# Cross-attention by convolution and a quantised feed-forward layer on one core: 288 columns a convolution instead of 320, and a new order of the work on all engines

## The chip, the core and the metric

The kernel runs on one NeuronCore of a Trainium2 chip. The core has five queues of instructions that run side by side and wait for each other by semaphores: TensorE (PE in the rows; its weight loads are PEld), VectorE (DVE), ScalarE (ACT), GpSimd (POOL) and SyncE (SP), which here issues all DMAs. The metric is the time of one execution in microseconds (us); lower is better.

## The reference, cut to what matters

```python
# x, ctx: (8, 256, 512); 32 heads of 8 rows; ssm_kernel (32, 512), D (32,)
q = layernorm(x)
kv = einsum('bhil,bhjl->bijhl', ctx_heads, ctx_heads)      # all 8x8 products of rows of one head
y  = causal_convolution(kv, ssm_kernel) + kv * D           # along the 512 positions, by FFT in the reference
x  = x + einsum('bijhl,bhil->bjhl', y, q_heads)
# feed-forward: rows are quantised to integers, weights to their signs times mean(|w|)
h = gelu(bit_linear(layernorm(x), w1, b1, 512))            # 512 -> 2048
x = x + bit_linear(h, w2, b2, 2048)                        # 2048 -> 512
# bit_linear: rms norm, scale = 127 / max|x|, round, product with sign(w), rescale, + b
```

## The kernel before, in words

The 256 rows are cut into 16 tiles of 16 rows (two heads) times 8 batches, 128 lines in all. The kernel is one software pipeline over tiles, written by hand: `iteration` for a tile t works on four tiles at once. It prepares tile t+1 (`prepare`: loads, first layer norm, `turn_c`, `turn_q`, the products of rows), convolves tile t (`convolve`), runs the residual, the second layer norm and the first product of tile t-1 (`first`), and the quantisation and second product of tile t-2 (`second`). In the code these tiles are `nxt`, `now`, `one` and `two_`. Two iterations at the start (0 and 1) also bring in the weights, iterations 4 to 13 are a hardware loop, and `drain` ends the last two tiles. Each engine has its own `iteration`, and runs its instructions strictly in that order; so the order in these functions, with the semaphores, is the whole schedule.

- Convolution (L490): the 512 positions are four blocks of 128. Block lb sums lb+1 products of a banded 128x128 matrix (`band`) with the products of rows (`prod`), in float32, into the PSUM bank `ps_y[lb]`. So a head has 1+2+3+4 = 10 products, each of which the trace shows as two matmuls, 20 a head and 40 a tile. Of the 8x8 pairs of rows only those at distances 4, 1, 2, 3 and 0 are convolved, in five groups of 64 columns: 320 columns (`NPR`). The group of distance 4 holds each of its pairs twice, 32 columns apart.
- VectorE multiplies each block with the queries (`multiply_q`, L1077 and L1081, two instructions a block, from PSUM into `z`), and adds the terms up in two folding steps (`fold`, L1092 and L1093; for head 0 also `fold_second_step`, L1100). POOL does the second step of head 1 (L956) and the last two sums of both heads (L960, L964) into `attn_t`.
- TensorE turns `attn_t` (`turn_attention`, L503) through the bank `ps_t`, which `turn_c` and `turn_q` use too; VectorE adds the input (`residual`, L1109), takes the statistics and the largest value; ScalarE centres and rounds (L739, L764); TensorE turns the rounded tokens (L509) and a small tile of bias factors (L510) in one group, VectorE places them (L1174), ScalarE places the factors (L773).
- `first_product` (L534, L538) writes four chunks alternately into two banks `ps_f`; ScalarE applies gelu and squares. The largest value and the sum of squares of a line give the scale of its second quantisation; ScalarE rounds (L817, L829), two transposing DMAs turn the integers into `gq_t`, and `second_product` (L550) uses them. ScalarE scales the result (L783, `scale_output`), POOL adds the residual (L984, `output`).

On TensorE the order of one iteration before is `turn_c`, convolution of head 0, `turn_attention`, convolution of head 1, first half of the second product, `turn_q`, more of the second product, tokens and factors, its last two matmuls, `first_product`.

## Time and profile before

| | |
|---|---|
| median of 3 runs (lowest to highest) | 380.47 us (380.38 to 381.39) |
| profiled execution: its own time, its span | 383.06 us, 381.3 us |
| busy share of the span: PE, DVE, ACT, POOL | 91%, 78%, 71%, 54% |
| mean granted TensorE clock | 0.981 |

The profiled execution gives durations; its own time lies 1.76 us above its span, and 2.59 us above the median of the runs. The page's slices show three stretches: a start of some 60 us in which the weights are loaded, a long even stretch in which TensorE is busy 90% or more of each slice, and an end of some 40 us in which the last tiles run out.

### The profile page before, as it was taken

The page shows a single profiled execution, that of the slowest core. Times are in us where ns is not written, and L with a number is a line of the kernel's source. Part 1 is how long each engine was busy: PE and PEld are TensorE (multiplying, and loading weights), DVE is VectorE, ACT ScalarE, POOL GpSimd, SP SyncE. Part 2 cuts the span into 40 slices and gives each one's busy share as a digit, 9 for nine tenths or more (in the row PEclk, how much of TensorE's full clock was granted, in tenths as well). Part 3 has the DMA queues.
Part 4 walks back from the last instruction along what each step waited for, and adds up shares of the span by engine and source line. Part 5 has one row for each costly group of instructions (what it writes and reads, how often), then busy time and mean ns, then how long its engine had stood idle before and what let it go on. Part 6 is the DMA issues. An engine that isn't in the chain of part 4 may idle for free. (4 is left out here: it accounts for less than half of the span.)

```text
span 381.3 us, 6450 instructions
## 1 busy us (share of the span) xinstructions
PE 347.2 (91%) x1650; PEld 212.7 (56%) x1650; DVE 297.5 (78%) x811; ACT 271.4 (71%) x527; POOL 206.2 (54%) x235
## 2 busy tenths in 40 slices
PE   1697888999999999999999999999999999998385
PEld 0475564657474656656564747565665656573142
DVE  4699967878778796978787877879687878787662
ACT  3696877778685858687776868595868877766461
POOL 5601814748474646657484847465665749447210
PEclk9998989999999999999999999999999999999799
DMA  6779852443517090716244261809081615031002
GB/s 184 254 250 328 238 146 84 80 114 78 146 40 182 3 217 3 181 39 142 78 97 123 58 162 27 193 0 220 0 187 34 141 52 101 11 77 34 1 0 55
DMA packets 47586, 41.56 MB, mean 109 GB/s; under 512 B 32009, under 2 KB 32009, under 8 KB 47570
## 3 DMA queue, kind: packets, MB, share of 16 engines
q1 hardware_dynamic: 47570, 41.37, 42.6%
q8 instruction: 7, 0.11, 0.1%
q14 instruction: 9, 0.07, 0.1%
HBM read 29.73 MB, written 4.29 MB: 89 GB/s over the span
## 5 line engine op out<-in xcount | busy, mean ns | idle before, releaser
L490 PE MATMUL ps_y<-prod,band 128*128 128x320 f32 x640 | 184.2, 442 | 1.3 <-DMA band<-kern_reversed 1.3
L490 PEld LDWEIGHTS ps_y<-prod,band 128*128 128x128 f32 x640 | 121.0, 194 | 47.7 <-issue 2.2
L933 POOL TENSOR_TENSOR prod<-c_ext 128x1024 f32<-128x1024 f32 x31 | 72.7, 2365 | 2.7 <-ACT c_ext L705 2.7
L534 PE MATMUL ps_f<-w1s,xq_t 128*128 128x512 bf16 x240 | 61.8, 380 | 4.6 <-DVE xq_t L1174 4.3
L1181 DVE TENSOR_REDUCE gmaxs<-g 128x1 f32<-128x512 f32 x60 | 41.0, 685 | 29.5 <-ACT g L792 29.5
L1077 DVE TENSOR_TENSOR z<-ps_y,q_ext 128x256 f32<-128x256 f32 x128 | 53.3, 417 | 4.2 <-PE ps_y L490 3.3
L550 PE MATMUL ps_f<-w2s,gq_t 128*128 128x512 bf16 x224 | 55.1, 379 | 0.0
L1081 DVE TENSOR_TENSOR z<-ps_y,q_ext 128x256 f32<-128x256 f32 x128 | 53.2, 416 | 0.5
L960 POOL TENSOR_TENSOR folded_head<-folded_head 128x96 f32<-128x96 f32 x31 | 12.1, 389 | 66.7 <-DVE folded_head L1100 65.4
L817 ACT ACTIVATE g<-g,rounder,to_int 128x1024 f32<-128x1024 f32 x29 | 35.8, 1234 | 14.5 <-DVE to_int L1151 14.5
L792 ACT ACTIVATE g<-ps_f,unit 128x512 f32<-128x512 f32 x60 | 41.3, 688 | 5.7 <-PE ps_f L538 5.7
L534 PEld LDWEIGHTS ps_f<-w1s,xq_t 128*128 128x128 bf16 x240 | 21.1, 97 | 38.0 <-issue 9.3
L956 POOL TENSOR_TENSOR folded_head<-folded_head 128x352 f32<-128x352 f32 (+1 forms) x30 | 24.3, 830 | 26.2 <-DVE folded_head L1093 26.2
L801 ACT ACTIVATE w_dump<-g 128x512 bf16<-128x512 f32 x60 | 37.3, 625 | 0.0
L773 ACT ACTIVATE xq_t<-ps_b 128x128 bf16<-128x128 bf16 x16 | 4.4, 277 | 39.8 <-PE ps_b L510 37.7
L550 PEld LDWEIGHTS ps_f<-w2s,gq_t 128*128 128x128 bf16 x224 | 20.6, 98 | 21.7 <-issue 2.2
L829 ACT ACTIVATE gq<-g 128x1024 bf16<-128x1024 int16 x28 | 29.6, 1057 | 1.7
L990 POOL TENSOR_TENSOR gsum<-gsum,inner_eps 128x1 f32<-128x1 f32 x16 | 3.0, 190 | 49.9 <-DVE gsum L1189 49.9
L1092 DVE TENSOR_TENSOR folded_head<-z 128x704 f32<-128x704 f32 x31 | 27.6, 890 | 0.0
L964 POOL TENSOR_TENSOR attn_t<-folded_head 128x256 f32<-128x256 f32 x31 | 23.0, 743 | 2.8 <-POOL folded_head L960 0.8
L538 PE MATMUL ps_f<-bias_rows,xq_t 128*128 128x512 bf16 x60 | 22.7, 379 | 0.0
L1109 DVE TENSOR_TENSOR x<-ps_t,x_res 128x512 f32<-128x512 f32 x16 | 11.1, 691 | 13.9 <-PE ps_t L503 13.9
(138 smaller groups left out, 511.1 us busy)
## 6 DMA issues: line engine op xcount, KB each, us to landing
band<-kern_reversed SPq DMA_DIRECT2D x32, 256.0 KB, 4.4
c_in<-in_ctx SPq DMA_DIRECT2D x16, 256.0 KB, 4.8
x_in<-in_x SPq DMA_DIRECT2D x16, 256.0 KB, 3.8
g<-in_L_ffn_w SPq DMA_DIRECT2D x8, 512.0 KB, 5.7
x_res<-in_x SPq DMA_DIRECT2D x16, 256.0 KB, 3.7
out<-y_out SPq DMA_DIRECT2D x16, 256.0 KB, 3.0
y_out<-in_L_ffn_w SPq DMA_DIRECT2D x4, 512.0 KB, 6.7
gq_t<-in_L_ffn_w SPq DMA_DIRECT2D x4, 512.0 KB, 6.1
```

Source lines behind the costliest of these rows:

```text
L490: last = nc.tensor.matmul(ps_y[lb][:, 0:NPR], band[p][:, head, at:at + P], prod[p][:, mb, head, :], start=(mb == 0), stop=(mb == lb))
L534: nc.tensor.matmul(bank[:], xq_t[:, kb, :], w1s[:, kb, n * L:(n + 1) * L], start=(kb == 0), stop=False)
L550: last = nc.tensor.matmul(bank[:], gq_t[:, kb, :], w2s[:, kb, :], start=(kb == 0), stop=(kb == KB - 1))
L792: nc.scalar.activation(g[:, n * L:(n + 1) * L], bank[:], ACT.Gelu, scale=unit1[p][:]).then_inc(g_ready, 1)
L801: nc.scalar.activation(square_dump[:, n % 2], g[:, n * L:(n + 1) * L], ACT.Square, accum_out=gsums[p][:, n:n + 1]).then_inc(squares_ready, 1)
L817: nc.scalar.activation(part, part, ACT.Identity, bias=rounder[:], scale=to_int2[p][:]).then_inc(rounded, 1)
L829: nc.scalar.activation(gq[:, at], g_halves[:, at], ACT.Copy, bias=-OFFSET).then_inc(gq_ready, 1)
L933: pe_.tensor_tensor(*products_of(p, half), ALU.mult).then_inc(prod_ready[half], 1)
L1077: v.tensor_tensor(view(z, at, [[CH8, HALF], [1, CH8]]), view(ps_y[lb], 0, [[CH8, HALF], [1, CH8]]), view(q_ext[p], q_at, [[B, HALF], [1, C ...
L1081: v.tensor_tensor(view(z, at + HALF * CH8, [[ROW + B, HALF], [1, CH8]]), view(ps_y[lb], CH8, [[CH8, HALF], [1, CH8]]), view(q_ext[p], q_at ...
L1092: v.tensor_tensor(*second, ALU.add).then_inc(fold_step, 1)
L1181: v.tensor_reduce(gmaxs[p][:, n:n + 1], g[:, n * L:(n + 1) * L], AX.X, ALU.max, apply_absolute_value=True).then_inc(gmaxs_ready, 1)
```

## The change

- The convolution leaves out the first 32 of the 320 columns (`SKIP`); the products with q read the remaining half of the first group twice.
- `multiply_q` now takes two blocks at once, in three instructions (three groups; the halved group, read twice; the second set of slots). Blocks 2 and 3 are convolved and multiplied first (`turn` 0), blocks 0 and 1 after them (`turn` 1).
- TensorE's order in a tile becomes: `turn_attention`, blocks 2 and 3 of head 0, `turn_c`, blocks 0 and 1, blocks 2 and 3 of head 1, `turn_tokens`, blocks 0 and 1, `turn_factors`, `turn_q`, `first_product`, `second_product` in one piece.
- The output moves from ScalarE and POOL to one VectorE instruction, an iteration later and early in it. The bias factors move from ScalarE to POOL, their turning becomes a step of its own. POOL now does the second folding step of both heads.
- ScalarE centres and makes q ahead of `place_c`, rounds the tokens inside the second quantisation, and signs the first weights ahead of the first `place_q`. SyncE loads the first weights and the second tile behind the store of the convolution kernel, and in the loop issues the residual and the store ahead of the transposing DMAs. The drain has the same parts in an order that follows from this.

```diff
     NPR = (HALF + 1) * CH8
+
+    SKIP = HALF * B
...
-        ps_y = [stack.enter_context(nc.psum_tensor(f"ps_y{i}", [P, L], F32)) for i in range(LB)]
+        ps_y_all = stack.enter_context(nc.psum_tensor("ps_y", [P, LB * L], F32))
+        ps_y = [ps_y_all[:, lb * L:(lb + 1) * L] for lb in range(LB)]
...
-            load_x_and_c(0, 1, False)
-            load_weights(range(0, 1))
+            sp.dma_start(b1_cols[:], b1.rearrange("(p n) -> p n", p=P)).then_inc(b1_in, 16)
             sp.wait_ge(kern_step, 2)
             sp.dma_start(kern_dram[:], kern_rev[:]).then_inc(kern_stored, 16)
-            load_weights(range(1, 2))
+            load_weights(range(0, 1))
+            load_x_and_c(0, 1, False)
             sp.wait_ge(kern_stored, 16)
             load_band(0, 0, False)
+            load_weights(range(1, 2))
...
+                    if lb % 2 == 0 and (head == 1 or not (isinstance(j, int) and t == 0)):
+                        pe.wait_ge(z_ready, LB * t + 2 * head + (0 if lb == 2 else 1) - 1)
                     for mb in range(lb + 1):
                         at = (LB - 1 - (lb - mb)) * P
-                        last = nc.tensor.matmul(ps_y[lb][:, 0:NPR], band[p][:, head, at:at + P],
-                                                prod[p][:, mb, head, :], start=(mb == 0), stop=(mb == lb))
+                        last = nc.tensor.matmul(ps_y[lb][:, SKIP:NPR], band[p][:, head, at:at + P],
+                                                prod[p][:, mb, head, SKIP:], start=(mb == 0), stop=(mb == lb))
...
-                bank = ps_f[p]
+                bank = ps_f[1 - p]
                 if blocks[0] == 0:
                     pe.wait_ge(gq_t_in[0], 16 * (t + 1))
-                    pe.wait_ge(g_ready, NCH * t + 3)
+                    pe.wait_ge(g_ready, NCH * (t + 1) + 3)
...
                 if start == 1:
                     total_weights()
...
-            place_c(0, 0)
-            square_c(0, 0, False)
-            make_q(0, 0)
-            place_q(0, 0, False)
...
+            place_c(0, 0)
+            square_c(0, 0, False)
+            make_q(0, 0)
+            sign_weights(range(0, 1))
+            place_q(0, 0, False)
...
+                if first and start != 1:
+                    centre(*one)
+                    if prepare:
+                        make_q(*nxt)
                 if prepare:
                     place_c(*nxt)
                     square_c(*nxt, first)
...
                 if second:
                     round_g(*two_, 0)
+                if first:
+                    round_tokens(*one)
+                if second:
                     quantise_g(*two_, 0, start != 2)
...
                 if first:
-                    bias_factors(*one, second)
-                    round_tokens(*one)
                     place_factors(*one, second)
-                if second:
-                    scale_output(*two_, start > 3)
...
                     pool.wait_ge(folded_ready, 2 * t + head + 1)
-                if head == 1:
                     for into, other in fold_folded(head):
                         pe_.tensor_tensor(into, into, other, ALU.add).then_inc(sum_step, 1)
...
+                v.tensor_tensor(view(z, at + CH8, [[ZS, 2], [CH8, HALF - 1], [1, CH8]]),
+                                view(ps_y_all, y_at + CH8, [[L, 2], [CH8, HALF - 1], [1, CH8]]),
+                                view(q_ext[p], q_at + B, [[2 * EXT, 2], [B, HALF - 1], [1, CH8]]), ALU.mult)
+                v.tensor_tensor(view(z, at, [[ZS, 2], [SKIP, 2], [1, SKIP]]),
+                                view(ps_y_all, y_at + SKIP, [[L, 2], [0, 2], [1, SKIP]]),
+                                view(q_ext[p], q_at, [[2 * EXT, 2], [SKIP, 2], [1, SKIP]]), ALU.mult)
+                v.tensor_tensor(view(z, at + HALF * CH8, [[ZS, 2], [ROW + B, HALF], [1, CH8]]),
+                                view(ps_y_all, y_at + CH8, [[L, 2], [CH8, HALF], [1, CH8]]),
+                                view(q_ext[p], q_at + HALF * B, [[2 * EXT, 2], [0, HALF], [1, CH8]]),
+                                ALU.mult).then_inc(z_ready, 1)
...
+            def output(j, p, reuse):
+
+                t = 2 * j + p
+                dve.wait_ge(second_ready, t + 1)
+                dve.wait_ge(x1_b2_ready, t + 1)
+                dve.wait_ge(unit2_ready, t + 1)
+                if reuse:
+                    dve.wait_ge(stored[p], 16 * j)
+                v.scalar_tensor_tensor(y_out[p], ps_f[1 - p][:], unit2[p][:], x1_b2[p][:],
+                                       ALU.mult, ALU.add).then_inc(y_ready, 1)
...
+                residual(*one, start > 2)
+                combine_squares(*two_)
+                stats2(*one)
+                if prepare:
+                    make_shift1(*nxt, True)
+                variance2(*one)
+                if start != 2:
+                    output(*before(j, p, 3)[:2], start > 4)
+                largest_of_g(*two_)
+                scale_g(*two_)
+                multiply_q(*now, 0, 0)
+                largest_centred(*one)
+                largest_of_tokens(*one)
+                scale_tokens(*one)
+                multiply_q(*now, 0, 1)
```

How the instructions stand on the engines in one tile of the even stretch follows, before and now. The line numbers of the rows now are those of the changed kernel.

TensorE, one whole tile before, from `turn_c` to the first chunk of the first product (w1s); ps_t, ps_y, ps_f and ps_b are banks of PSUM:

```order
L462 MATMUL ps_t<-ident,c_in 128x128 x4
L490 MATMUL ps_y<-prod,band 128x320 x10
L503 MATMUL ps_t<-ident,attn_t 128x128 x4
L490 MATMUL ps_y<-prod,band 128x320 x10
L550 MATMUL ps_f<-w2s,gq_t 128x512 x8
L473 MATMUL ps_t<-ident,q_rev 128x128 x4
L550 MATMUL ps_f<-w2s,gq_t 128x512 x6
L509 MATMUL ps_b<-ident_bf,cent 128x128 x4
L510 MATMUL ps_b<-ident_bf,factors 128x128
L550 MATMUL ps_f<-w2s,gq_t 128x512 x2
L534 MATMUL ps_f<-w1s,xq_t 128x512 x4
L538 MATMUL ps_f<-bias_rows,xq_t 128x512
```

The same engine now, from `turn_attention` on:

```order
L508 MATMUL ps_t<-ident,attn_t 128x128 x4
L497 MATMUL ps_y<-prod,band 128x288 x7
L468 MATMUL ps_t<-ident,c_in 128x128 x4
L497 MATMUL ps_y<-prod,band 128x288 x10
L514 MATMUL ps_b<-ident_bf,cent 128x128 x4
L497 MATMUL ps_y<-prod,band 128x288 x3
L518 MATMUL ps_b<-ident_bf,factors 128x128
L479 MATMUL ps_t<-ident,q_rev 128x128 x4
L546 MATMUL ps_f<-w1s,xq_t 128x512 x4
L550 MATMUL ps_f<-bias_rows,xq_t 128x512
```

Three more pairs of w1s rows follow in both; now the 16 matmuls with w2s come behind them in one row. The turn of attn_t went from the middle of the convolution to the head of the tile, the tokens (cent) from ahead of the first product into head 1, and the second product from ahead of the first product to behind it.

VectorE before, late in a tile, from the third block of head 1 to the placing of the tokens (xq_t) ahead of the folds of head 1:

```order
L1077 TENSOR_TENSOR z<-ps_y,q_ext 128x256
L1081 TENSOR_TENSOR z<-ps_y,q_ext 128x4x64
L1092 TENSOR_TENSOR folded_head<-z 128x4x176
L1093 TENSOR_TENSOR folded_head<-z 128x4x128
L1100 TENSOR_TENSOR folded_head<-folded_head 128x4x88
L1100 TENSOR_TENSOR folded_head<-folded_head 128x4x64
L1077 TENSOR_TENSOR z<-ps_y,q_ext 128x256
L1081 TENSOR_TENSOR z<-ps_y,q_ext 128x4x64
L1174 TENSOR_SCALAR xq_t<-ps_b 128x512
```

VectorE now, from the second turn of head 0 to the end of its fold; folded_head is what the folds write:

```order
L1081 TENSOR_TENSOR z<-ps_y,q_ext 128x2x192
L1084 TENSOR_TENSOR z<-ps_y,q_ext 128x2x64
L1087 TENSOR_TENSOR z<-ps_y,q_ext 128x2x4x64
L1099 TENSOR_TENSOR folded_head<-z 128x4x176
L1174 TENSOR_SCALAR xq_t<-ps_b 128x512
L1101 TENSOR_TENSOR folded_head<-z 128x4x128
```

Two more groups of the three products (head 1) and the two folds of head 1 follow. The second folding step of head 0 (the two rows folded_head from folded_head) is gone from this engine, and the placing of the tokens stands inside the fold of head 0.

POOL before, the end of one tile's work, from the output to the last sum of head 1:

```order
L984 TENSOR_TENSOR y_out<-y_out,x_b 128x512
L925 TENSOR_TENSOR rstd<-var,minus_half 128x1
L933 TENSOR_TENSOR prod<-c_ext 128x4x256 x2
L969 TENSOR_TENSOR norm<-var,minus_half 128x1
L978 TENSOR_TENSOR x_b<-x,b_all 128x512
L960 TENSOR_TENSOR folded_head<-folded_head 128x4x24
L964 TENSOR_TENSOR attn_t<-folded_head 128x4x64
L956 TENSOR_TENSOR folded_head<-folded_head 128x4x88
L956 TENSOR_TENSOR folded_head<-folded_head 128x4x64
L960 TENSOR_TENSOR folded_head<-folded_head 128x4x24
L964 TENSOR_TENSOR attn_t<-folded_head 128x4x64
```

POOL now, from the sum with b2 on:

```order
L964 TENSOR_TENSOR x_b<-x,b_all 128x512
L920 TENSOR_TENSOR prod<-c_ext 128x4x256
L977 TENSOR_TENSOR factors<-per_unit,ones 128x3
L979 TENSOR_TENSOR per_unit<-per_unit,factors 128x1
L977 TENSOR_TENSOR factors<-per_unit,ones 128x3
L979 TENSOR_TENSOR per_unit<-per_unit,factors 128x1
L983 TENSOR_TENSOR factors<-per_unit,ones 128x3
L920 TENSOR_TENSOR prod<-c_ext 128x4x256
L942 TENSOR_TENSOR folded_head<-folded_head 128x4x88
L942 TENSOR_TENSOR folded_head<-folded_head 128x4x64
L946 TENSOR_TENSOR folded_head<-folded_head 128x4x24
L950 TENSOR_TENSOR attn_t<-folded_head 128x4x64
```

The output is gone, the five instructions of the bias factors stand between the two products of rows, and the fold of folded_head that stood once now stands for head 0 as well; the same four rows follow for head 1.

## Rows read from the trace of the kernel before

**Rows 1.** Six even tiles: us, busy us (instructions) PE, PEld, DVE, ACT, POOL, PE clock, DMA.

```profile
203.98:327.66 123.68, 122.28 (x559) 74.73 (x559) 100.01 (x289) 93.42 (x186) 76.38 (x84) 1.00 0.40 92
```

**Rows 2.** Timeline of PE, one tile: start us, duration us, engine, line, what.

```profile
203.98 1.03 PE L534 MATMUL ps_f<-w1s,xq_t 128*128 128x512 bf16 x4 [0.26 <-DVE xq_t L1174]
...
208.35 0.60 PE L462 MATMUL ps_t<-ident,c_in 128*128 128x128 f32 x4
208.78 5.55 PE L490 MATMUL ps_y<-prod,band 128*128 128x320 f32 x20
214.17 0.60 PE L503 MATMUL ps_t<-ident,attn_t 128*128 128x128 f32 x4
...
223.73 0.59 PE L550 MATMUL ps_f<-w2s,gq_t 128*128 128x512 bf16 x2
224.59 0.39 PE L534 MATMUL ps_f<-w1s,xq_t 128*128 128x512 bf16 x1 [0.26 <-DVE xq_t L1174]
```

**Rows 3.** Groups by line and form, same six tiles: count, busy us, mean ns.

```profile
L933 POOL TENSOR_TENSOR prod<-c_ext 128x1024 f32<-128x1024 f32 x12 | 28.1, 2365 | 0.0
L1077 DVE TENSOR_TENSOR z<-ps_y,q_ext 128x256 f32<-128x256 f32 x48 | 20.0, 416 | 0.4
L1092 DVE TENSOR_TENSOR folded_head<-z 128x704 f32<-128x704 f32 x13 | 11.5, 881 | 0.0
L1093 DVE TENSOR_TENSOR folded_head<-z 128x512 f32<-128x512 f32 x12 | 8.2, 684 | 0.0
```

**Rows 4.** Timeline of DVE: two neighbouring products with q in the even stretch.

```profile
213.19 0.42 DVE L1077 TENSOR_TENSOR z<-ps_y,q_ext 128x256 f32<-128x256 f32 x1
...
213.52 0.41 DVE L1081 TENSOR_TENSOR z<-ps_y,q_ext 128x256 f32<-128x256 f32 x1
```

**Rows 5.** Timeline at the end, PE and DVE: attention turned to tokens scaled.

```profile
351.87 0.66 PE L503 MATMUL ps_t<-ident,attn_t 128*128 128x128 f32 x4 [1.17 <-DVE attn_t L1409]
...
352.56 0.69 DVE L1109 TENSOR_TENSOR x<-ps_t,x_res 128x512 f32<-128x512 f32 x1 [0.15 <-PE ps_t L503]
...
354.37 0.48 DVE L1416 TENSOR_SCALAR cent<-x,mv 128x512 f32<-128x512 f32 x1
...
354.88 0.69 DVE L1133 TENSOR_REDUCE cmax<-cent 128x1 f32<-128x512 f32 x1
...
356.30 0.20 DVE L1146 TENSOR_SCALAR unit<-biggest,w_mean 128x1 f32<-128x1 f32 x1
```

**Rows 6.** Timeline of POOL: second fold and sums of head 1, even stretch.

```profile
329.08 1.62 POOL L956 TENSOR_TENSOR folded_head<-folded_head 128x352 f32<-128x352 f32 x2 [1.74 <-DVE folded_head L1093]
...
331.25 0.72 POOL L964 TENSOR_TENSOR attn_t<-folded_head 128x256 f32<-128x256 f32 x1
```

**Rows 7.** Timeline at the end: DVE and POOL adding at the same time.

```profile
347.41 1.25 POOL L964 TENSOR_TENSOR attn_t<-folded_head 128x256 f32<-128x256 f32 x1
...
348.00 1.21 DVE L1093 TENSOR_TENSOR folded_head<-z 128x512 f32<-128x512 f32 x1
```

**Rows 8.** Timeline of PE: the weights' total and the first chunk, iteration 1.

```profile
49.23 3.44 PE L490 MATMUL ps_y<-prod,band 128*128 128x320 f32 x6
52.46 0.41 PE L573 MATMUL ps_f<-abs_sum,ones 128*128 128x2 f32 x2
...
59.36 1.02 PE L534 MATMUL ps_f<-w1s,xq_t 128*128 128x512 bf16 x4 [1.64 <-DVE xq_t L1174]
```

**Rows 9.** Timeline of PE and DVE: iteration 15, its tokens, the last output.

```profile
332.10 1.24 PE L490 MATMUL ps_y<-prod,band 128*128 128x320 f32 x4
...
358.40 0.61 PE L509 MATMUL ps_b<-ident_bf,cent 128*128 128x128 bf16 x4 [4.79 <-ACT cent L764]
...
377.22 0.75 DVE L1211 SCALAR_TENSOR_TENSOR y_out<-ps_f,unit,x_b 128x512 f32<-128x512 f32 x1 [3.14 <-PE ps_f L684]
```

**Rows 10.** Busy time by engine in two stretches of the start (columns as above).

```profile
34.00:35.20 1.20, 0.21 (x2) 0.00 (x0) 1.20 (x4) 0.87 (x2) 0.00 (x0) 1.00 1.04 404
...
37.00:39.00 2.00, 2.00 (x6) 1.03 (x4) 2.00 (x4) 2.00 (x3) 0.23 (x1) 0.50 1.03 422
```

More of the change, by code:

```diff
@@ L406, in iteration @@
                     load_band(*before(j, p, -1)[:2])
+                    load_residual(*before(j, p, -1)[:2])
+                if second and not start:
+                    store(*before(j, p, 3)[:2])
+                if second:
+                    wait_for_gq(*before(j, p, 2)[:2], 0, not start)
+                if further:
+                    load_x(j + 1, p)
+                if second:
+                    turn_g(0)
+                    wait_for_gq(*before(j, p, 2)[:2], 1, not start)
                 if further:
@@ L626, in iteration, with first_product_last @@
                     pe.wait_ge(w_mean_ready, 1)
[L627 to L630 removed]
+                if first:
+                    first_product(*one, second, second and start != 2)
+                if second and prepare:
+                    second_product(*two_, range(0, KB))
+            def first_product_last(chunks):
                 for n in chunks:
@@ L1087, in fold @@
+            def fold(j, p, head, reuse, parts=range(2)):
                 t = 2 * j + p
-                dve.wait_ge(z_ready, 2 * LB * t + (head + 1) * LB)
-                if reuse:
-                    dve.wait_ge(attn_ready, 2 * t + head - 1)
                 second, first = fold_rows(head)
-                v.tensor_tensor(*second, ALU.add).then_inc(fold_step, 1)
-                last = v.tensor_tensor(*first, ALU.add)
-                last.then_inc(fold_step if head == 0 else folded_ready, 1)
@@ L1096, in fold_second_step @@
-            def fold_second_step(j, p):
-                for step, (into, other) in enumerate(fold_folded(0)):
-                    dve.wait_ge(fold_step, 3 * (2 * j + p) + 1 + step)
-                    last = v.tensor_tensor(into, into, other, ALU.add)
-                last.then_inc(folded_ready, 1)
+                if 0 in parts:
+                    dve.wait_ge(z_ready, LB * t + 2 * head + 2)
+                    if reuse:
+                        dve.wait_ge(attn_ready, 2 * t + head - 1)
+                    v.tensor_tensor(*second, ALU.add)
@@ L1103, in residual @@
+                if 1 in parts:
+                    v.tensor_tensor(*first, ALU.add).then_inc(folded_ready, 1)
             def residual(j, p, reuse):
@@ L1330, in iteration @@
                     largest_centred(*one)
-                if first and start != 1:
-                    residual(*one, start > 2)
-                if start == 1:
                     mean_of_weights()
-                if convolve and start != 1:
-                    multiply_q(*now, 0, range(3, LB), parts=range(0, 1))
-                if first and start != 1:
-                    stats2(*one)
-                if convolve and start != 1:
-                    multiply_q(*now, 0, range(3, LB), parts=range(1, 2), first=first)
@@ L1373, in iteration @@
-                if first:
-                    place_tokens(*one, second)
-                if start == 0:
-                    place_weights(range(8, 10))
-                if convolve:
-                    fold(*now, 1, start > 0)
-                if first and prepare:
+                    make_shift1(*nxt, False)
+                    largest_of_tokens(*one)
+                    scale_tokens(*one)
+                    multiply_q(*now, 1, 0)
+                    fold(*now, 0, True)
+                    multiply_q(*now, 1, 1)
@@ L1380, in iteration @@
+                place_tokens(*one, True)
+                if prepare:
+                    fold(*now, 0, True, range(1, 2))
+                multiply_q(*now, 1, 0)
+                multiply_q(*now, 1, 1)
+                fold(*now, 1, True)
+                if prepare:
                     largest_g(*one, range(0, 3))
```

408 lines of the change are left out of this document (183 added, 225 removed).

## The prediction

> **What bounds the kernel now.** I read the table of busy time by stretch first. In six whole tiles of the even stretch TensorE is busy 122.28 of 123.68 us, with the clock granted in full; VectorE 100.01, ScalarE 93.42, POOL 76.38 [rows 1]. That is 20.61 us a tile, of which the engines work 20.4, 16.7, 15.6 and 12.7. So TensorE sets the pace, and a tile gets shorter by what leaves TensorE, as long as no chain through the other engines becomes longer than a tile. Next I read one tile of TensorE from start to start, since ends are modelled [rows 2]: first product 4.37 (203.98 to 208.35, 20 matmuls), turning c 0.43, ten convolution products 5.39 (208.78 to 214.17), turning the attention 0.43, ten more 5.39, and from there to 224.59 the rest, 4.60. One wait is left: the last two matmuls of the second product start at 223.73 and take 0.43 at 0.216 each, so they end at 224.16, and the first product starts at 224.59. The row names VectorE placing the tokens as its cause. So 0.43 us a tile is waiting, all else is work.
>
> The program has three parts: iterations 0 and 1 until about 63.7 (first chunk at 59.36 [rows 8] and 4.37 of first product), thirteen iterations 2 to 14, and iteration 15 with the drain from about 331.9 to 381.3 [rows 9]; (331.9 - 63.7)/13 is 20.63.
>
> **The change on TensorE.** A convolution matmul of 320 columns takes 5.39/20 = 0.2695 us. The four 128-column turns of c take 0.43, so 0.1075 each [rows 2]: both are 0.84 ns a column, so there is no fixed part. 32 columns less give 27 ns, times 40 is 1.08 us a tile. Were a fixed part hidden there, the gain would be less, at worst nothing; the two rows agree so closely that I take it whole. The number of weight loads stays. The tokens are now turned inside head 1, and between that and the first product stand 6 convolution matmuls, the factors and the turn of q, 1.46 + 0.43 = 1.9 us. Placing the tokens is one VectorE pass over 512 elements from PSUM, at most the 0.69 of the residual [rows 5], so the wait of 0.43 goes. Splitting the factors off and joining the second product add no instruction. TensorE then needs 20.61 - 1.08 - 0.43 = 19.10 a tile.
>
> **What could be late instead.** The attention is now turned first, so its chain must close within a tile. I count from the start of that turn (0). VectorE's residual starts 0.69 later, and its mean and variance are out 1.81 after that [rows 5], 2.5; the shift of the next tile and the sum of squares about 0.1, 2.6; the new output on VectorE 0.75 less an overlap of about 0.08 [rows 9], 3.3; four small scale instructions 0.7 (like those from 355.57, the end of cmax, to 356.30 [rows 5]), 4.0. Blocks 2 and 3 are convolved by 0.43 + 14 x 0.2425 + 0.25 = 4.08. So both sides are there together.
>
> The three new multiplications are not in the trace. 256 elements take 416 ns [rows 3] and 512 elements 690 (the residual, [rows 5]), so about 1.07 ns an element. Neighbours start 0.33 apart where one takes 0.42 [rows 4], so a start costs about 0.06. 384 + 128 + 512 elements are 1.10, with three starts 1.27 us; without any overlap, at 0.14 a start, it is 1.52, the upper bound. Then: products 5.35, largest value to unit 1.62 (354.88 to 356.50 [rows 5]) 6.97, products 8.24, first fold of head 0 0.88 [rows 3] 9.1, tokens (TensorE has turned them at 9.1 + 0.5) 10.0, second fold 0.68 10.7, products of head 1 2.54, 13.2, folds 1.57, 14.8. POOL's second fold and sums take 2.89 (329.08 to 331.97 [rows 6]) and a hand-over of 0.1: 17.8, while TensorE is ready for the next turn at 19.10. So 1.3 us to spare.
>
> That is the lower bound. At the end of the program VectorE's fold and POOL's sum meet: the fold of 512 elements took 1.21 instead of 0.684, POOL's sum 1.25 instead of 0.72 [rows 3, 6, 7]. Beside the products with q POOL's large product keeps its 2365 ns [rows 3]. Before, POOL waited while VectorE folded; now its products of rows and its sums of head 0 run then. With the second fold of head 0 and both folds of head 1 lengthened so (0.5 and 0.8), the chain closes at 19.1: no time to spare, no time lost. I take the lengthened sum, since the program now puts these additions side by side, and 19.2 a tile.
>
> The Trainium skill ("GPSIMD Engine Reference", section "Key points") says that POOL shares its SBUF interfaces with VectorE and collides with VectorE instructions that have two SBUF inputs. The rows above agree: folds have two, the products with q one. By that rule the chain closes at 19.1, without it at 17.8; the bound by TensorE hardly moves.
>
> The bias factors on POOL: five instructions on one or three elements, bounded by 0 and by 0.72 each (the sum of 256 elements [rows 6]), so 3.6 at most. They begin when VectorE has scaled the tokens (7.0) and a product of 2.37 is done (begun at about 5.4, so 7.8); at the 0.3 that I take they end at 9.3, and TensorE wants them at 10.8; at the upper bound at 11.4, which costs 0.6. POOL's whole load is 12.7 and 1.6 for head 0 and 1.5 here, 15.8 without counting off the output: below 19.1. ScalarE loses work. SyncE's store and residual come ahead of the transposing DMAs, but wait only for things that VectorE has done by 3.3; the integers need a scale that is out at 4.0 and two passes of ScalarE behind it: hidden.
>
> **Start and end.** The total of the weights now stands behind 14 convolution matmuls instead of 6 [rows 8]. Six took 3.2 there, half speed; eight more cost 1.9 to 4. From the total to the first chunk it was 6.9; now VectorE has ten small instructions in a row there (1.6), two groups of products and a fold (1.27 + 1.57 + 1.27) and the tokens, 6.1. I take 1.1 later; the first weights signed ahead of the first q bring 0.6 (0 to 2). In iteration 2 no second product yet covers the last gelu, so VectorE's residual is 2 us late, of which the convolution covers all but 0.9. Together 1.4 us lost, -2 to +4.
>
> In iteration 15 TensorE used 26.5 us until it turned tile 15's tokens (331.9 to 358.40 [rows 9]). Now: convolution and tokens 10.5, first product until 14.9, half the second product until 16.6 while VectorE and POOL finish the attention (15.5), turn, residual at 17.3, scale 3.7 later (352.56 to 356.30 [rows 5]), rounding on ScalarE and the hand-over 1.0 (a pass over 512 elements, 0.69 on VectorE): 22.0. That is 4.5 less; the factors no longer stand ahead of the rounding and of the last first product: 4.7, bounds 3 and 6.
>
> **The sum.** 63.7 + 1.4 = 65.1; 13 x 19.2 = 249.6 gives 314.7; 49.4 - 4.7 = 44.7 gives a span of 359.4. Plus 1.76 is 361.2 for a profiled execution (before 383.06), less 2.59 is **358.6** as a median (before 380.47). The likeliest case itself reaches from 355 to 362.
>
> **The rivals.**
> *The attention chain sets the pace.* If the products do not overlap (+0.25, four times) on top of the lengthened folds, the chain closes at 20.1 and every tile takes that: 13 x 0.9 = 11.7 more, 370. For it: nothing is to spare in the lengthened sum. Against it: 1.3 is to spare in the other, and neighbours did overlap [rows 4]. At half of it, 364.
> *TensorE falls out of step with its clock: slower.* Place: the turn of the attention at the head of each tile, behind which all of TensorE queues. After a stretch in which TensorE worked 0.21 of 1.20 us, the next convolution ran at a granted clock of 0.50, that is 1.2 instead of 2.4 GHz [rows 10]; six matmuls took 3.2 to 3.4 instead of 1.6. If the attention came 1 us late in each tile (chain at 20.1) and this followed each time, a tile would take 20.1 + 1.7 = 21.8, 1.2 more than now: 13 x 1.2 = 15.6, with the terms of start and end 393 or, if the wait is larger, more. It decides from a chain of about 20.1 on. Against it: one wait of 0.43 a tile went with a full clock through the even stretch. The Trainium skill ("TensorE: Matmul & The Clock Gate", section "HAM oscillation — how this bites in real kernels") describes such a swing with waits longer than these; by that page the time would stay at 370.
> *The columns were hidden anyway.* If weight loads and not columns set the convolution, only 0.43 a tile and the end would be gained: 13 x 0.43 + 4.7 - 1.4 = 8.9, 371.6. Against it: the 128-column turns run at the same rate a column with the same loads.
> *The start gains.* If the loads and signs start 3 us earlier and nothing is late in iteration 2, 354.
>
> **How the numbers follow.** TensorE's own pace 0.62 (358.6); the chain 0.22 (364 to 370); hidden columns 0.05; the start 0.06; the clock 0.04; no change within 0.3% (about what a measurement of this kernel can tell) 0.01. The range from 354 to 368 holds the first and the start and most of the chain, about 0.82. Faster 0.95, same 0.01, slower 0.04.
>
> **What would show it.** Convolution matmuls 243 ns apart; no idle time of TensorE ahead of the first product; the turn of the attention less than 0.2 us late; folds beside POOL's sums lengthened to about 1.2; a tile of 19.1 to 19.3. It is wrong if TensorE idles in each tile ahead of the attention or of head 1, or if the clock falls there.

## The result and the profile after

The changed kernel takes 378.60 us, the median of 8 runs (376.20 to 379.23). The kernel before, run beside it, takes 380.82 (380.38 to 382.05, 8 runs). The ratio is 0.9921, with a 95% interval of 0.9894 to 0.9948: 0.8% faster, a gain that is clear of the scatter but under 2%, and 2.2 us instead of the 21.9 of the prediction. The profiled execution has a time of its own of 378.88 and a span of 377.1. Medians and ranges below leave out executions more than 1.5% above the fastest of their kernel: one of 389.01 us with 320 columns (with it the median is the 386.7 that an expectation names) and one of 365.04 us of the fastest version.

The table of busy time by stretch, over five whole tiles of the even stretch of the changed kernel (columns as in [rows 1]):

```profile
111.05:212.07 101.02, 96.89 (x460) 62.14 (x465) 94.35 (x215) 69.50 (x125) 74.25 (x100) 1.00 0.44 104
```

A tile takes 101.02/5 = 20.20 us; it was 20.61 [rows 1]. TensorE is no longer busy throughout: 4.1 us of the five tiles are idle, 0.83 a tile. VectorE's busy time rose from 16.7 to 18.9 a tile, though the only new work that it got is the output, 0.75 [rows 9], and the second folding step of head 0 left it. The timeline of PE over one tile of the changed kernel shows where TensorE waits:

```profile
191.77 0.65 PE L508 MATMUL ps_t<-ident,attn_t 128*128 128x128 f32 x4 [0.79 <-POOL attn_t L950]
192.31 3.66 PE L497 MATMUL ps_y<-prod,band 128*128 128x288 f32 x14
195.81 0.60 PE L468 MATMUL ps_t<-ident,c_in 128*128 128x128 f32 x4
196.25 5.02 PE L497 MATMUL ps_y<-prod,band 128*128 128x288 f32 x20
201.10 0.39 PE L514 MATMUL ps_b<-ident_bf,cent 128*128 128x128 bf16 x4
...
207.65 3.62 PE L562 MATMUL ps_f<-w2s,gq_t 128*128 128x512 bf16 x16
212.07 0.66 PE L508 MATMUL ps_t<-ident,attn_t 128*128 128x128 f32 x4 [0.81 <-POOL attn_t L950]
```

The 20 convolution matmuls from 196.25 to 201.10 take 4.85, 243 ns each as forecast (270 in [rows 2]), and nothing waits ahead of the first product. But the attention comes 0.8 late. The timelines of DVE and POOL in the same tile show why:

```profile
197.30 0.68 DVE L1133 TENSOR_REDUCE cmax<-cent 128x1 f32<-128x512 f32 x1
197.48 2.36 POOL L920 TENSOR_TENSOR prod<-c_ext 128x1024 f32<-128x1024 f32 x1 [0.57 <-ACT c_ext L722]
...
200.31 0.89 DVE L1099 TENSOR_TENSOR folded_head<-z 128x704 f32<-128x704 f32 x1
200.34 0.91 POOL L977 TENSOR_TENSOR factors<-per_unit,ones 128x3 bf16<-128x3 f32 x1
...
201.75 2.36 POOL L920 TENSOR_TENSOR prod<-c_ext 128x1024 f32<-128x1024 f32 x1
201.96 2.70 DVE L1101 TENSOR_TENSOR folded_head<-z 128x512 f32<-128x512 f32 x1
204.58 0.55 DVE L1081 TENSOR_TENSOR z<-ps_y,q_ext 128x384 f32<-128x384 f32 x1
...
209.14 1.61 POOL L942 TENSOR_TENSOR folded_head<-folded_head 128x352 f32<-128x352 f32 x2 [1.43 <-DVE folded_head L1101]
...
211.29 0.73 POOL L950 TENSOR_TENSOR attn_t<-folded_head 128x256 f32<-128x256 f32 x1
```

VectorE's second fold of head 0 took 0.68 before [rows 3]. Here it starts 0.21 after POOL's product of rows and ends at 204.66, 0.55 after that product (204.11): about as long as it takes alone. It was not slowed, it was held until POOL's instruction was over. The same holds the other way: a POOL instruction on three elements, 0.20 elsewhere, takes 0.91 beside the fold of 200.31, and ends as that fold does. POOL's product keeps its 2.36. The groups of the even stretch say that this is no single case (mean in ns in the last column before the idle time):

```profile
L1101 DVE TENSOR_TENSOR folded_head<-z 128x512 f32<-128x512 f32 x22 | 37.3, 1694 | 0.0
L1099 DVE TENSOR_TENSOR folded_head<-z 128x704 f32<-128x704 f32 x22 | 23.0, 1046 | 1.7
```

Half of the 22 folds of 512 elements are head 0's and take 2.51 to 2.78, the others are head 1's and take 0.68: the mean is 1.69 ([rows 3]: 0.684). The start, in the timeline of PE (it answers to [rows 8]):

```profile
50.73 1.03 PE L578 MATMUL ps_f<-ident_bf,x_b 128*128 128x128 bf16 x8 [3.00 <-ACT x_b L825]
51.56 6.20 PE L497 MATMUL ps_y<-prod,band 128*128 128x288 f32 x14
57.59 0.28 PE L585 MATMUL ps_f<-abs_sum,ones 128*128 128x2 f32 x2
...
63.59 0.26 PE L518 MATMUL ps_b<-ident_bf,factors 128*128 128x128 bf16 x1 [3.20 <-DVE xq_t L1174]
...
70.11 0.60 PE L508 MATMUL ps_t<-ident,attn_t 128*128 128x128 f32 x4
```

The weights' total comes at 57.59 instead of 52.46, and iteration 2 begins at 70.11 instead of 63.7. The second product of iteration 14 ends at 332.1, where I let iteration 15 begin (its attention is turned at 332.89, behind a wait of 0.63). So 377.1 is 70.1 + 13 x 20.15 + 45.0, where the prediction had 65.1 + 13 x 19.2 + 44.7: 5.0 of the miss lie in the start, 12.4 in the even stretch, 0.3 at the end. The other 2.3 are the step from a profiled execution to a median: 2.59 before, 0.28 here.

### The profile page after: what moved, and what is told of

Its sections match the earlier page's. It is cut to its first block, busy times and chain, and to the rows that moved or that the text cites. A ratio compares the mean times of both kernels' runs of the same rounds, so it can differ in the third digit from the quotient of the medians.

```text
span 377.1 us, 6324 instructions
## 1 busy us (share of the span) xinstructions
PE 332.4 (88%) x1633; PEld 214.3 (57%) x1650; DVE 322.7 (86%) x731; ACT 245.4 (65%) x433; POOL 241.5 (64%) x332
## 4 chain that ended last, share of the span: by engine, by line
POOL 35%; PE 30%; issue 14%; DVE 11%; ACT 4%; DMA 4%; POOLq 1%; SPq 0%; DVEq 0%; ACTq 0%
PE ps_y L497 20%; POOL prod L920 11%; POOL folded_head L942 10%; POOL attn_t L950 5%; POOL factors L977 3%; POOL folded_head L946 3%; PE ps_t L508 2%; PE ps_t L468 2%; PE ps_f L700 2%; DVE z L1087 2%; POOL per_unit L979 2%; PE ps_f L546 2%; DMA gq_t<-in_L_ffn_w 1%; DVE z L1081 1%; DMA g<-in_L_ffn_w 1%
## 5 line engine op out<-in xcount | busy, mean ns | idle before, releaser
L497 PE MATMUL ps_y<-prod,band 128*128 128x288 f32 x640 | 170.7, 418 | 1.1 <-DVE z L1087 1.1
L942 POOL TENSOR_TENSOR folded_head<-folded_head 128x352 f32<-128x352 f32 (+1 forms) x60 | 49.1, 841 | 43.0 <-DVE folded_head L1101 43.0
L756 ACT ACTIVATE cent<-x,neg_mean 128x512 f32<-128x512 f32 x15 | 10.8, 721 | 65.0 <-DVE neg_mean L1126 65.0
L562 PE MATMUL ps_f<-w2s,gq_t 128*128 128x512 bf16 x224 | 50.8, 379 | 0.0
L1101 DVE TENSOR_TENSOR folded_head<-z 128x512 f32<-128x512 f32 x31 | 46.4, 1496 | 0.0
L1087 DVE TENSOR_TENSOR z<-ps_y,q_ext 128x512 f32<-128x512 f32 x64 | 43.5, 679 | 0.0
L1081 DVE TENSOR_TENSOR z<-ps_y,q_ext 128x384 f32<-128x384 f32 x64 | 35.1, 549 | 5.8 <-PE ps_y L497 5.6
L1099 DVE TENSOR_TENSOR folded_head<-z 128x704 f32<-128x704 f32 x31 | 32.5, 1050 | 1.9
L964 POOL TENSOR_TENSOR x_b<-x,b_all 128x512 f32<-128x512 f32 x16 | 20.4, 1278 | 5.2 <-DVE y_out L1204 3.7
L722 ACT ACTIVATE c_ext<-ps_t 128x512 f32<-128x512 f32 (+1 forms) x32 | 13.9, 487 | 11.0 <-PE ps_t L468 11.0
```

The costliest lines, as they stand in the source:

```text
L497: last = nc.tensor.matmul(ps_y[lb][:, SKIP:NPR], band[p][:, head, at:at + P], prod[p][:, mb, head, SKIP:], start=(mb == 0), stop=(mb == lb))
L562: last = nc.tensor.matmul(bank[:], gq_t[:, kb, :], w2s[:, kb, :], start=(kb == 0), stop=(kb == KB - 1))
L942: pe_.tensor_tensor(into, into, other, ALU.add).then_inc(sum_step, 1)
L1081: v.tensor_tensor(view(z, at + CH8, [[ZS, 2], [CH8, HALF - 1], [1, CH8]]), view(ps_y_all, y_at + CH8, [[L, 2], [CH8, HALF - 1], [1, CH8]]) ...
L1087: v.tensor_tensor(view(z, at + HALF * CH8, [[ZS, 2], [ROW + B, HALF], [1, CH8]]), view(ps_y_all, y_at + CH8, [[L, 2], [CH8, HALF], [1, CH8]]),
L1101: v.tensor_tensor(*first, ALU.add).then_inc(folded_ready, 1)
```

## The experiments

Theory A: VectorE's additions of two SBUF operands and POOL's instructions exclude each other, so the fold waits for all of POOL's product, and the attention chain, 1.5 us longer by it, sets the tile. Its rivals: the fold is slow for another reason, the two engines share a rate, or VectorE's load sets the pace. The start is a case of its own. All times of a tile below are turn of attention to turn of attention, iteration 2 to 15, over 13; counted so, the changed kernel has 20.21 (the 20.15 above and in the expectations stops ahead of iteration 15's wait).

**The fold early.** Both folds of head 0 ahead of the tokens:

```diff
                 multiply_q(*now, 0, 1)
                 if prepare:
-                    fold(*now, 0, True, range(0, 1))
+                    fold(*now, 0, True)
                 place_tokens(*one, True)
-                if prepare:
-                    fold(*now, 0, True, range(1, 2))
```

> In the even stretch of the changed kernel VectorE's second fold of head 0 (128x512) takes 2.70 us instead of 0.68, beside POOL's product of rows (2.36). Here both folds of head 0 stand ahead of the tokens, so the second one is over before POOL begins that product. Theory A, an addition of two SBUF operands on VectorE is held until POOL's instruction ends: the fold takes about 0.7, VectorE is 2 us earlier at head 1, POOL's bias factors are held by the folds instead and end 0.7 later, its product is 202.5 to 204.9, its sums follow until about 211.0, and a tile takes 19.3 to 19.6 instead of 20.15; 14 tiles give 367 to 370 us. Theory B, the fold is slow for another reason (VectorE's own queue, transfers) or VectorE's load of 18.75 in 20 sets the pace: 377 to 380, and the fold stays over 2 us.

Measured: 369.49 us (368.76 to 370.07), a tile of 19.41. Timeline of DVE, POOL and PE:

```profile
197.40 0.68 DVE L1101 TENSOR_TENSOR folded_head<-z 128x512 f32<-128x512 f32 x1
197.62 0.52 POOL L979 TENSOR_TENSOR per_unit<-per_unit,factors 128x1 f32<-128x1 f32 x1
...
198.37 2.36 POOL L920 TENSOR_TENSOR prod<-c_ext 128x1024 f32<-128x1024 f32 x1
...
199.00 0.68 DVE L1087 TENSOR_TENSOR z<-ps_y,q_ext 128x512 f32<-128x512 f32 x1
...
200.68 2.27 POOL L942 TENSOR_TENSOR folded_head<-folded_head 128x352 f32<-128x352 f32 x2
...
200.97 1.39 DVE L1099 TENSOR_TENSOR folded_head<-z 128x704 f32<-128x704 f32 x1
202.29 1.21 DVE L1101 TENSOR_TENSOR folded_head<-z 128x512 f32<-128x512 f32 x1
...
206.76 0.72 POOL L950 TENSOR_TENSOR attn_t<-folded_head 128x256 f32<-128x256 f32 x1
207.53 0.66 PE L508 MATMUL ps_t<-ident,attn_t 128*128 128x128 f32 x4
```

The fold is back at 0.68, and 9.1 us are gained (8.9 if each kernel is set against the kernel before run beside it), as theory A expected. The folds now hold two small instructions of POOL instead (0.52 for 0.19 here), and TensorE turns the attention right behind POOL's last sum (207.48). The products with q, with one operand in PSUM, now lie beside POOL's product and keep 0.68: what is held is not VectorE as such. The early folds move the meeting, they don't end it: head 1's folds now lie beside POOL's sums of head 0 and take 1.39 and 1.21, where they take 0.89 and 0.68 alone, and the sums take 2.27 instead of 1.62.

**POOL's second product in four pieces,** from iteration 2 on. The fold still meets it:

```diff
+                if half == 1 and pieces > 1:
+                    for k in range(pieces):
+                        last = pe_.tensor_tensor(*products_of(p, half, k), ALU.mult)
+                    last.then_inc(prod_ready[half], 1)
+                    return
                 pe_.tensor_tensor(*products_of(p, half), ALU.mult).then_inc(prod_ready[half], 1)
...
-                    multiply_c(*nxt, 1)
+                    multiply_c(*nxt, 1, pieces=4)
```

> POOL's second product of rows is cut into four instructions of 256 elements (about 0.65 to 0.75 each) from iteration 2 on; nothing else changes, so the fold still meets it. Theory A (held until the POOL instruction in progress ends): the fold takes 0.7 to 1.4 us instead of 2.70, the next quarter on POOL is held by the fold, the four together last about 3.3, and a tile takes 19.3 to 19.7: 367 to 371 us. Theory B (the two engines share the memory's ports at a lower rate while both work): POOL is busy without a gap as before, the fold still takes 2.4 us or more, and the time is 377 to 381.

Measured: 377.26 us (375.08 to 377.92), a tile of 20.01. Timeline of DVE and POOL:

```profile
201.95 3.24 POOL L927 TENSOR_TENSOR prod<-c_ext 128x256 f32<-128x256 f32 x4
202.15 1.08 DVE L1111 TENSOR_TENSOR folded_head<-z 128x512 f32<-128x512 f32 x1
...
205.15 2.26 POOL L952 TENSOR_TENSOR folded_head<-folded_head 128x352 f32<-128x352 f32 x2
...
209.05 1.62 POOL L952 TENSOR_TENSOR folded_head<-folded_head 128x352 f32<-128x352 f32 x2
```

On the mechanism theory A is right: the fold takes 1.08, so it waits for one quarter only, although POOL has work without a gap; for a shared rate 2.4 or more was expected. On the time it is wrong. Counted from the turn of the attention (191.96 here, 191.77 in the changed kernel), VectorE began head 1 at 11.2 instead of 12.8. But POOL's product ended at 13.2 instead of 12.3, and its sums of head 0 then met VectorE's folds of head 1 and took 2.26 instead of 1.62. So the sums of head 1 start at 17.1 instead of 17.4, and that is all the gain: the hold had moved from VectorE to POOL. That also speaks against VectorE's load as what sets the pace: its fold is 1.6 us shorter here, and a tile only 0.2.

**The hold put elsewhere.** On top of the early folds, POOL's order is changed and VectorE's is not:

```diff
                     multiply_c(*nxt, 0, first)
+                if prepare and start >= 2:
+                    multiply_c(*nxt, 1)
                 if first:
                     bias_factors(*one, second)
-                if prepare and start >= 2:
-                    multiply_c(*nxt, 1)
```

> Early folds, and on POOL the second product of rows ahead of the bias factors. Nothing changes on VectorE, but POOL's product (2.36) now begins about 0.5 before VectorE's first fold of head 0 (128x704). Theory A (an addition with two SBUF operands is held until POOL's instruction ends): that fold takes about 2.4 us instead of 0.89 and the second one 0.7; the factors come about 0.8 late for TensorE, and a tile takes 19.8 to 20.3: 374 to 380 us. Theory B (it is the second fold, its place or its operands that is slow): the first fold stays at 0.9, and only the late factors count, 370 to 376.

Measured: 390.92 us (390.75 to 391.22), a tile of 21.06, slower than the kernel before (ratio 1.0255, 1.0229 to 1.0281). Timeline of POOL, DVE and PE:

```profile
182.87 4.68 POOL L920 TENSOR_TENSOR prod<-c_ext 128x1024 f32<-128x1024 f32 x2 [0.62 <-ACT c_ext L722]
...
185.67 2.63 DVE L1099 TENSOR_TENSOR folded_head<-z 128x704 f32<-128x704 f32 x1
187.50 0.85 POOL L977 TENSOR_TENSOR factors<-per_unit,ones 128x3 bf16<-128x3 f32 x1
188.22 0.68 DVE L1101 TENSOR_TENSOR folded_head<-z 128x512 f32<-128x512 f32 x1
...
189.82 0.23 PE L518 MATMUL ps_b<-ident_bf,factors 128*128 128x128 bf16 x1 [1.44 <-POOL factors L983]
```

Now the first fold is held (2.63 instead of 0.89) and the second is not: it is the meeting that counts, not which fold. The time was beyond the range expected. The factors came 1.44 late, not 0.8, since two of their small instructions were held by the folds in turn, and TensorE waits for them in each tile.

**320 columns again,** in the changed kernel and with the early folds:

```diff
-                        last = nc.tensor.matmul(ps_y[lb][:, SKIP:NPR], band[p][:, head, at:at + P],
-                                                prod[p][:, mb, head, SKIP:], start=(mb == 0), stop=(mb == lb))
+                        last = nc.tensor.matmul(ps_y[lb][:, 0:NPR], band[p][:, head, at:at + P],
+                                                prod[p][:, mb, head, :], start=(mb == 0), stop=(mb == lb))
```

> The convolution of the changed kernel computes 320 columns again (the first 32 are not read). If in the changed kernel the attention chain sets the pace, TensorE's 1.08 us more a tile mostly fill its wait of 0.8 there: about 0.3 to 0.4 a tile more (20.45 to 20.55) and 2 to 3 in the first two iterations, 383 to 386 us. If TensorE set the pace, 16 tiles of 1.08 would be added: 394 to 396.

> Both folds of head 0 ahead of the tokens (as in the run with the early fold) and 320 columns again. Theory A, the tile is the longer of TensorE's work and the attention chain: with 320 columns TensorE's work is 19.4 + 1.08 = 20.5 a tile, so the early fold gains almost nothing here, 0.15 of 20.64 a tile, 384 to 386.5 us against 386.7. If the gain of the early fold (9.1 us) were a cost of its own, independent of TensorE's work, 377 to 378.

Measured: 385.62 us (382.93 to 387.73), a tile of 20.64; with the early folds 378.52 (377.27 to 379.37), a tile of 20.25. The first agrees: of 1.08 us more work a tile, 0.43 shows, since 14 of the 40 matmuls stand in the attention chain (14 x 27 ns = 0.38) and the rest fills TensorE's wait. The second was expected wrongly. I had taken the 19.41 of the early folds for TensorE's own work; it was still the chain's. With 320 columns and early folds TensorE does not wait in the even stretch, as the table of busy time over ten tiles of that run shows (columns as in [rows 1]):

```profile
110.36:312.29 201.93, 201.93 (x931) 125.09 (x930) 172.65 (x430) 138.97 (x250) 160.89 (x201) 1.00 0.44 104
```

So its work is 20.19 a tile there, 20.25 with the longer first and last ones, and without the columns 20.25 - 1.08 = 19.17. The profiled executions of the two lie 8.3 us apart. The tiles are 5.1 of that (13 x 0.39), and the start is 2.8 (72.02 against 69.25 at iteration 2): the clock was at half in other stretches of it.

**One POOL addition nearly left out,** to see whether 19.17 is true. This stands on the fastest version below:

```diff
-                    for into, other in fold_folded(head):
+                    for step, (into, other) in enumerate(fold_folded(head)):
+                        if head == 1 and step == 0:
+                            into, other = few_of_rows(head)
                         pe_.tensor_tensor(into, into, other, ALU.add).then_inc(sum_step, 1)
```

> The fastest version so far (early folds, order of the start, first tokens earlier), in which POOL's first addition for head 1's sums (128x352, 0.88 us) covers 32 elements only; so most of one addition of head 1 is left out. With the early folds a tile took 19.41, in the fastest version 19.34, and TensorE's turn of the attention still came right behind POOL's last sum. Theory A, TensorE's own work is 20.25 (tile of the run with early folds and 320 columns) less 1.08 = 19.17, and POOL's sums add the rest: POOL closes 0.6 earlier and a tile takes 19.15 to 19.25, about 359 to 361 us. Theory B, TensorE itself takes 19.35: the tile stays, 361 to 364. The start scatters by 2 us between runs, so the tile in the trace decides.

Measured: 358.54 us (357.75 to 358.92), a tile of 19.17, against 19.34. Timeline of PE and POOL:

```profile
213.48 3.62 PE L567 MATMUL ps_f<-w2s,gq_t 128*128 128x512 bf16 x16
...
215.53 0.73 POOL L958 TENSOR_TENSOR attn_t<-folded_head 128x256 f32<-128x256 f32 x1
216.93 0.60 PE L513 MATMUL ps_t<-ident,attn_t 128*128 128x128 f32 x4
```

POOL closes at 216.26, 0.67 ahead of TensorE, and TensorE starts the turn 3.45 after the second product (16 x 0.216). Theory A again: TensorE's own tile is 19.17, and 19.13 over ten even tiles (102.17 to 293.44). The time is a little below the range expected.

**The start.** Two orders of iteration 1 of the changed kernel: the total of the weights comes after 6 matmuls of head 1 again, as before the change, and VectorE's sum of stage 11 stands ahead of all products with q:

```diff
-                convolve_head(*now, 1, range(2, 4))
+                convolve_head(*now, 1, range(2, 3))
                 if start == 1:
                     total_weights()
+                convolve_head(*now, 1, range(3, 4))
...
                 if start == 1:
                     stats1(*nxt)
+                    sum_weights(11)
                     multiply_q(*now, 0, 0)
...
-                    sum_weights(11)
```

> In iteration 1 of the changed kernel VectorE's sum of the weights' stage 11 is placed ahead of the products with q that wait for 14 convolution matmuls, and TensorE takes the total of the weights after block 2 of head 1 instead of after blocks 2, 3, 0 and more. Theory A, the two orders cost the start its 5 us: the last weight load is issued 2.7 earlier, the total comes at about 53 instead of 57.6, iteration 2 begins at about 65.5 instead of 70.1, and the time is 373 to 375 us. Theory B, the loads themselves are late: only the eight convolution matmuls in front of the total are won, 375 to 376.5. Theory C, iteration 2 waits for something else: 377 to 379.

Measured: 376.13 us (373.99 to 378.28). Timeline of PE:

```profile
39.04 1.09 PE L468 MATMUL ps_t<-ident,c_in 128*128 128x128 f32 x4 [1.05 <-ACT q_ext L742]
...
54.13 0.35 PE L585 MATMUL ps_f<-abs_sum,ones 128*128 128x2 f32 x2 [0.38 <-DVE abs_sum L1287]
54.35 3.64 PE L497 MATMUL ps_y<-prod,band 128*128 128x288 f32 x14
...
67.61 0.60 PE L508 MATMUL ps_t<-ident,attn_t 128*128 128x128 f32 x4
```

From the turn of c in iteration 1 to iteration 2 it is 28.6 us here, 33.7 in the changed kernel (36.40 to 70.11) and 28.4 before: in this stretch the two orders together win the 5.1 of theory A. What each of them wins alone was not run. The median fell by 2.5 only, into theory B's range, since the turn of c came 2.6 later in this run. In eight kernels whose instructions are the same up to there it came at 35.0 to 39.0. ScalarE waited for a load of weights until 32.35 in the changed kernel and until 34.98 here, so this part of the start scatters with the arrival of the weights; why it does stays open.

Part of the 5.1 is also the clock: 14 convolution matmuls of head 1 took 3.64 here, and the 14 at 51.56 in the changed kernel 6.20. The two kernels with 320 columns have the same instructions in this part. Their tables of busy time over one stretch (columns as in [rows 1], the granted clock is the third number from the end), first without and then with the early folds:

```profile
50.00:57.00 7.00, 4.86 (x25) 3.62 (x24) 5.01 (x13) 4.19 (x6) 3.58 (x3) 0.76 0.99 234
50.00:57.00 7.00, 4.91 (x33) 3.63 (x31) 4.89 (x13) 4.32 (x8) 3.54 (x3) 1.00 0.99 269
```

From the turn of c to iteration 2 the first took 33.6 us and the second 30.5. In the six kernels with the order of the changed kernel the clock was at half for some time between 49 and 58 us in five, in the four with the new order in none. So how much of the 5.1 the order costs by itself, and whether it decides the clock, is not shown.

**Put together,** early folds and the order of the start, and in a second version the first tile's tokens placed ahead of VectorE's last products with q in iteration 1:

```diff
                     fold(*now, 0, True)
+                    place_tokens(*one, False)
                     multiply_q(*now, 1, 1)
-                    place_tokens(*one, False)
```

> The early folds together with the order of the start (sum of stage 11 ahead of the products with q, total of the weights after block 2 of head 1). From the turn of c in iteration 1 to iteration 2 it was 33.5 us with the early fold, 28.6 with the order of the start, and 28.4 before the change. If the two gains add, a tile stays at 19.4 and the time is 369.5 less 5.1, 364.4; since the weight loads of the start came at times 2.6 apart in programs that are the same up to there, 363.5 to 367. If the shorter start only uncovers another wait in iteration 2, 368 to 370.

> As the run with early folds and the order of the start, and VectorE places the first tile's tokens ahead of the last products with q of iteration 1 instead of behind them. TensorE waited 2.85 us for these tokens. They come 1.27 earlier (three products with q); POOL's attention of tile 1 closes 65.98 against TensorE's 67.6 in the run with the order of the start, so it may close no earlier than now: 1.0 to 1.3 less than the run without it, 362.5 to 366 us. If POOL's sums of tile 1 decide, no difference.

Measured: 366.01 us (364.51 to 366.10), and 362.36 (359.31 to 362.87), ratios to before of 0.9589 (0.9565 to 0.9613) and 0.9521 (0.9493 to 0.9550). The two gains are both there: the stretch from the turn of c to iteration 2 is 28.85 and a tile 19.41, and the time is 3.5 below the early folds alone. The tokens brought 3.6 where 1.0 to 1.3 was expected, and the median lies just below the range. From the turn of c to iteration 2 the difference is 1.9 (28.85 and 27.0; the clock was at half from 59.8 to 63.3 in the first and not in the second), in the tiles 0.9 (13 x 0.07); the rest is not accounted for. In the second version the table of waits of PE (us in total, times, longest) names POOL's sums as next, in iteration 2:

```profile
PE ps_t L508 <- POOL attn_t L951: 1.2, 1, 1.2
```

## Why the prediction was wrong

**The work of TensorE was right.** 27 ns a matmul, no wait ahead of the first product, 19.10 a tile: measured 243 ns, none, 19.17 (19.13 over ten even tiles).

**The attention chain is the step that failed.** The prediction had it close at 19.1 and wrote "no time to spare, no time lost"; it closed at 20.25. Counted from the turn at 191.77, against the working: products with q of head 0 begun 4.26 (4.08), unit out 7.2 (7.0), first fold done 9.4 (9.1), tokens placed 10.3 (10.0), second fold done 12.9 (11.2), products of head 1 done 15.4 (13.7), folds done 17.3 (16.1), sums done 20.25 (19.1). All agree within 0.3 up to the second fold. That term was 0.68 + 0.5 and measured 2.70; head 1's folds gave back 0.5 (1.84 together instead of 2.37).

The 0.5 was read from [rows 7] as a slowing by so much. It is a wait. The fold there starts at 348.00 and ends at 349.21; POOL's sum, 347.41 + 1.25, ends at 348.66, and the fold 0.55 after it. The 1.25 of the sum is a wait too, for VectorE's first fold, which ends at 348.08 in the timeline of DVE of the kernel before:

```profile
347.15 0.93 DVE L1092 TENSOR_TENSOR folded_head<-z 128x704 f32<-128x704 f32 x1
```

So its price was never 0.5: it is what is left of the other engine's instruction, up to 2.36 beside a product of rows [rows 3]. The working saw that POOL's products of rows would now run while VectorE folds, and priced that meeting by one with a sum of 0.72.

The Trainium skill ("GPSIMD Engine Reference", section "Key points") names the instructions that collide, and the runs agree: folds were held (2.70 and 2.63), products with q from PSUM were not (0.68).

**The rival of the chain had the right place and the wrong cause.** That its number is near is luck. Its tile of 20.1 was reached (20.15 to 20.21), but by the hold and not by missing overlap: three starts of a group of products took 1.26 (204.58 to 205.84), the 1.27 of the working. Its 370 us holds 358.6 and 13 x 0.9, so it has the start as forecast.

**The start was mis-sized: 1.4 us lost, measured 6.4, outside -2 to +4.** The 0.9 of iteration 2 that the 1.4 holds came as forecast (a wait of 0.91 for VectorE), but it lies within the thirteen tiles; up to 70.1 the working had 0.5. Eight more matmuls ahead of the total cost 3.2 (from the last weights turned to the total 6.9, before 3.7), most of them at half clock like the six of [rows 8], where I took the low end of 1.9 to 4. That VectorE's sum of stage 11 now stood behind products with q that wait for 14 convolution matmuls, where it had waited behind products for 6, was in no term: the last weights were turned at 50.73 instead of 48.77 (the line below, timeline of PE before), 2.0 later. Of these 1.1 were there at the turn of c already, where signing the first weights earlier was to bring 0.6. From the total to the first chunk it was 7.2 (6.1 forecast, 6.9 before; 64.8 is 0.216 ahead of 65.02, where the record of one matmul is missing), and the first product ran partly at half clock, 5.3 instead of 4.4.

```profile
48.77 0.62 PE L566 MATMUL ps_f<-ident_bf,x_b 128*128 128x128 bf16 x8 [2.08 <-ACT x_b L841]
```

**The end was right** (4.7 forecast; 49.4 before and 45.0 after are 4.4), and so were the bias factors: they took 0.2 each and 2.0 in all with a hold, and TensorE did not wait for them. The clock stayed at full in the even stretch; the rival of the clock did not occur. The step from the profiled execution to the median, -2.59, was taken from one execution of the kernel before; here it was -0.28.

With the folds early and the two orders of iteration 1 of the run on the start the kernel takes 366.0, within the range given; the two steps above are what separated 378.6 from it. What remains to 358.6 is 0.2 a tile that POOL's sums still cost (2.2 to 3.1 us in all), the start and the step to the median.

## What to carry to other kernels

When a change puts two engines' work side by side, list which instructions will meet, and price a collision as a wait for the rest of the other instruction, not as a rate. Long instructions on the slower engine are then the ones to place; moving one fold was worth 9.1 us, 0.8 a tile. Look also at where the instructions meet after the move. And once a tile's bound moves from an engine to a chain, work taken off that engine does not show until the chain is shortened too: 1.08 us of columns a tile showed as 0.43.

## What the runs showed of the hardware

- In these traces an addition on VectorE with both operands in SBUF and an addition or product on POOL (its operands in SBUF too) took turns, whole instruction by whole instruction. The later one is held to the end of the other: 0.68 became 2.70 beside 2.36, 0.89 became 2.63, on POOL 0.20 became 0.91. With POOL's work in quarters the fold took 1.08 and the four quarters 3.24. VectorE's instructions with at most one operand in SBUF kept their times beside POOL's product: a product with q 0.68 and a largest value (cmax) 0.68, as with POOL idle (337.73 and 338.33 in the changed kernel).
- In the first 70 us TensorE's granted clock fell to half (1.2 of 2.4 GHz) in different stretches in two kernels that were the same there. From 50 to 57 us it was 0.76 on average in one and 1.00 in the other, though TensorE had waited 2.14 and 2.09 us for the last weights in it; the 14 matmuls of 320 columns ahead of the weights' total took 5.26 and 3.99.
